# Attention probabilities turned on chip: permuted key columns and four placing DMAs per step

**Profile.** One profiled execution on the slowest core, in us unless ns is written; L12 is line 12 of the kernel. 1 busy time (PEld: TensorE's weight loads), 2 busy tenths in 40 slices (PEclk: granted clock), 3 DMA queues, 4 the chain that ended last, 5 costly groups with the idle time before them and its releaser, 6 DMA issues.

```text
span 1919.3 us, 27681 instructions
## 1 busy us (share of the span) xinstructions
PE 1308.6 (68%) x8456; PEld 897.9 (47%) x8456; DVE 953.7 (50%) x1701; ACT 708.4 (37%) x1597; POOL 574.8 (30%) x573
## 2 busy tenths in 40 slices
PE   5666656667656566686666666676665665899997
PEld 3444444446434344474444444554443444656564
DVE  7544444444444444554444455644444454366765
ACT  4333333333333333333333233433333333334443
POOL 2323333322323233323333333223232321133332
PEclk7777777779777777797778787887777777999999
DMA  6444444544444444444444444434444444121211
GB/s 184 117 127 115 129 115 129 142 106 122 109 130 114 130 114 128 111 121 114 121 115 129 115 129 117 127 99 111 132 112 133 111 129 101 50 89 50 100 50 66
DMA packets 178752, 217.94 MB, mean 114 GB/s; under 512 B 72944, under 2 KB 95600, under 8 KB 177520
## 3 DMA queue, kind: packets, MB, share of 16 engines
q1 hardware_dynamic: 177472, 216.56, 42.2%
q10 hardware_dynamic: 1200, 0.39, 0.1%
HBM read 23.99 MB, written 2.23 MB: 14 GB/s over the span
## 4 chain that ended last, share of the span: by engine, by line
SPq 61%; PE 19%; issue 10%; DVE 6%; ACT 4%; DMA 1%; POOL 0%; POOLq 0%; ACTq 0%; DVEq 0%
SPq L346 53%; SPq L333 4%; PE o_out L545 4%; PE o_out L695 2%; PE o_out L462 1%; PE rows L445 1%; ACT work L780 1%; SPq L316 1%; PE rows L446 1%; PE rows L447 1%; PE rows L503 1%; PE proj_bank L462 1%; DMA probsT<-work 1%; DVE neg_max L1143 1%; SPq L354 1%
## 5 line engine op out<-in xcount | busy, mean ns | idle before, releaser
L545 PE MATMUL o_out<-probsT,v_g 128*64 128x128 f32 (+1 forms) x3328 | 482.4, 473 | 536.5 <-DMA probsT<-work 257.4
L545 PEld LDWEIGHTS o_out<-probsT,v_g 128*64 128x64 f32 x3328 | 342.7, 211 | 662.5 <-issue 467.4
L1157 DVE STREAM_TRANSPOSE work<-work 128x768 f32<-128x768 f32 (+5 forms) x352 | 317.6, 930 | 378.7 <-DMA probsT<-work 368.0
L1143 DVE TENSOR_REDUCE neg_max<-rows 128x1 f32<-128x1024 f32 (+3 forms) x256 | 249.8, 1017 | 200.6 <-PE rows L506 200.5
L780 ACT ACTIVATE work<-rows,neg_max 128x1024 f32<-128x1024 f32 (+3 forms) x256 | 242.5, 951 | 248.6 <-DVE neg_max L1143 248.6
L989 POOL TENSOR_TENSOR turned<-turned,cf 128x512 f32<-128x512 f32 x92 | 100.6, 1094 | 585.7 <-DMA turned<-raw 585.7
L1186 DVE TENSOR_TENSOR attnT<-o_out,probsT 128x256 f32 (+1 forms) x128 | 54.1, 423 | 260.4 <-PE o_out L545 260.3
L1006 POOL COPY inv_wide<-inv_sum 128x256 f32<-128x256 f32 x128 | 51.0, 398 | 420.4 <-DVE inv_sum L1152 420.0
L763 ACT ACTIVATE qh<-roped 128x512 fp32r<-128x512 f32 x62 | 39.1, 631 | 340.8 <-POOL roped L1024 340.6
L754 ACT ACTIVATE raw<-proj_bank 128x512 f32<-128x512 f32 x92 | 54.6, 594 | 231.5 <-PE proj_bank L447 231.0
L780 ACT ACTIVATE work<-small,neg_max 128x128 f32<-128x128 f32 (+3 forms) x256 | 133.4, 536 | 0.0
(11 more groups left out here) (186 smaller groups left out, 2016.0 us busy)
## 6 DMA issues: line engine op xcount, KB each, us to landing
probsT<-work SPq DMA_DIRECT2D x2048, 64.0 KB, 2.0
turned<-raw SPq DMA_DIRECT2D x188, 128.0 KB, 2.1
kk<-kk SPq DMA_DIRECT2D x16, 512.0 KB, 3.0
kl<-kl SPq DMA_DIRECT2D x16, 512.0 KB, 3.7
v_g<-v_all SPq DMA_DIRECT2D x32, 256.0 KB, 3.1
probsT<-scratch SPq DMA_DIRECT2D x4, 2048.0 KB, 7.1
attnT<-scratch SPq DMA_DIRECT2D x4, 2048.0 KB, 7.0
slab_a<-w_qk SPq DMA_DIRECT2D x15, 256.0 KB, 2.6
```

The source lines that it names most:

```text
L545: ins = mm(dst.rearrange("p (k c i) -> p k c i", c=QUADS, i=QUAD), v_g[p][:, t, :], x, start=t == 0, stop=t == big_w - 1)
L1143: V.tensor_reduce(neg_max[:, s % 2, h:h + 1], rows[h][:, 0:big_w * 128], AX_X, ALU.max, negate=True).then_inc(max_ready, 1)
L1157: return V.transpose(dst, probs[:, first * 128:end * 128].rearrange("p (k c i) -> p k c i", c=QUADS, i=QUAD))
```

**Old kernel.**

- time, median of 3 runs: 1922.01 us (1920.81 to 1925.49)
- profiled execution: its time / its span: 1921.49 us / 1919.3 us
- PE busy / granted clock, mean: 1308.6 us (68%) / 0.816
- DVE busy: 953.7 us (50%)
- ACT busy: 708.4 us (37%)
- POOL busy: 574.8 us (30%)
- DMAs that place turned blocks: 2048, 64 KB each, 2.0 us from issue to landing

**Computes.**

```python
for b in range(4):                              # S = 1024 tokens, 128 wide; 4 key/value heads x 4 query heads, D = 64
    h = layernorm(x[b])
    q, k, v = h @ Wq, h @ Wk, h @ Wv            # rotary embedding on q and k
    p = softmax(q @ k.T / 8 + causal_mask)      # per query head, 1024 x 1024, lower triangle
    x[b] += layernorm((p @ v) @ Wo)
# then: linear, SwiGLU, gate with top 4 of 8 experts and a shared expert, linear, SwiGLU, layernorm, residual add
```

**Change tried.** Within each tile of 128 keys, the key columns are written in another order, by the copy and the subtraction that make the two parts of the rotated keys, and the mask of the diagonal block follows that order. One DMA then takes a quarter of the source partitions and spreads it over all 128 target partitions: 4 per step instead of 16. VectorE turns all 18 blocks; TensorE turns the inverse sums alone, and ScalarE copies 256 columns instead of 512. The gate's small tiles move into a work buffer.

```diff
-BY_PE = 2
-BY_DVE = BLOCKS - BY_PE
-FOLD_DMAS = QUADS * QUADS
+FOLDS = 3
...
+def key_order(x):
+    return x.rearrange("p (t j c) -> p t c j", j=QUAD, c=QUADS)
+def key_slots(x):
+    return x.rearrange("p (t c j) -> p t c j", j=QUAD, c=QUADS)
...
             def move_folds(b, g, s):
-                src, dst = (x.rearrange("p (c k i) -> p c k i", c=QUADS, i=QUAD) for x in (folded[s % 2], probsT[:, s % 2, :]))
-                sp.wait_ge(big_folded, 2 * step_index(b, g, s) + 2)
+                dst = probsT[:, s % 2, :].rearrange("p (a x) -> p a x", a=QUADS)
+                src = folded[s % 2].rearrange("p (c x) -> p c x", c=QUADS)
+                sp.wait_ge(fold_done, FOLDS * step_index(b, g, s) + FOLDS)
                 sp.sem_inc(spacer, 1)
-                if s % STEPS_P:
-                    sp.wait_ge(small_folded, small_folds(b, g, s))
-                    sp.sem_inc(spacer, 1)
                 sp.wait_ge(pv_done, step_index(b, g, s) + 1)
                 for a in range(QUADS):
-                    for c in range(QUADS):
-                        sp.dma_start(dst[QUAD * c:QUAD * c + QUAD, a, SLOTS - BY_DVE:SLOTS, :],
-                                     src[QUAD * a:QUAD * a + QUAD, c, :, :]).then_inc(fold_in[s % 2], 16)
+                    sp.dma_start(dst[:, a, 2 * QUAD:], src[QUAD * a:QUAD * a + QUAD, :, :]).then_inc(fold_in[s % 2], 16)
...
-                pe.wait_ge(exp_done, 4 * sigma + 8)
-                for q in range(BY_PE):
-                    nc.tensor.transpose(proj_bank[:, q * 128:q * 128 + 128], probs[:, q * 128:q * 128 + 128], ident)
                 pe.wait_ge(sum_spread, sigma + 1)
...
-                dst = kk[0] if k < 2 else qh[0 if k < PROJ_A else 1]
-                A(dst[:, cols], roped[:, k % 2, :], ACT.Copy).then_inc(rope_high, 1)
+                if k < 2:
+                    A(key_slots(kk[0][:, cols]), key_order(roped[:, k % 2, :]), ACT.Copy).then_inc(rope_high, 1)
+                else:
+                    A(qh[0 if k < PROJ_A else 1][:, cols], roped[:, k % 2, :], ACT.Copy).then_inc(rope_high, 1)
...
             def exponentials(b, g, s, big, depth):
                 if big and depth:
-                    g1, s1 = earlier(g, s, 1)
-                    act.wait_ge(big_folded, 2 * sigma)
-                    if s1 % STEPS_P:
-                        act.wait_ge(small_folded, small_folds(b, g1, s1))
-                if not big:
-                    act.wait_ge(turn_full, sigma + 2)
+                    act.wait_ge(fold_done, FOLDS * sigma)
...
-                P.tensor_tensor(low[:, cols], roped[:, k % 2, :], high[:, cols], ALU.subtract).then_inc(rope_low, 1)
+                if k < 2:
+                    P.tensor_tensor(key_slots(kl[0][:, cols]), key_order(roped[:, k % 2, :]), key_slots(kk[0][:, cols]),
+                                    ALU.subtract).then_inc(rope_low, 1)
+                else:
+                    P.tensor_tensor(ql[p][:, cols], roped[:, k % 2, :], qh[p][:, cols], ALU.subtract).then_inc(rope_low, 1)
...
             def fold_small(b, g, s):
-                n = s % STEPS_P
-                if n:
-                    fold(s, BY_PE, 2 * widths(n)[0]).then_inc(small_folded, 1)
+                fold(s, 0, 2 * widths(s % STEPS_P)[0])
...
-    cb[:, C_TRIQ:C_TRIQ + 128] = np.where(at[None, :] > at[:, None], MASKED, 0.0)
+    key_at = at.reshape(QUAD, QUADS).T.reshape(-1)
+    cb[:, C_TRIQ:C_TRIQ + 128] = np.where(key_at[None, :] > at[:, None], MASKED, 0.0)
```

More of the change, by code:

```diff
@@ L69, in block_at @@
     return 2 * small_w + h * big_w if big else h * small_w
[L72 to L79, removed]
 def fold_landed(b, g, s):
-    return 16 * FOLD_DMAS * ((b * HKV + g) * (STEPS_G // 2) + s // 2 + 1)
+    return 16 * QUADS * ((b * HKV + g) * (STEPS_G // 2) + s // 2 + 1)
 def half_of(k):
@@ L167, in build @@
         roped = sb("roped", [128, 2, HALF])
-        work = sb("work", [128, (BLOCKS + 2 * BY_DVE) * 128])
-        probs = work[:, 0:BLOCKS * 128]
-        folded = [work[:, (BLOCKS + i * BY_DVE) * 128:(BLOCKS + i * BY_DVE + BY_DVE) * 128] for i in range(2)]
+        work = sb("work", [128, 3 * BLOCKS * 128])
+        probs, *folded = [work[:, i * BLOCKS * 128:(i + 1) * BLOCKS * 128] for i in range(3)]
         probsT = sb("probsT", [128, 2, SLOTS * 128])
@@ L179, in build @@
         cb_raw = attnT[:, 2:4, :, :].rearrange("p s a t -> p (s a t)")[:, 0:C_BF]
-        ninth = [work[:, n * HALF:n * HALF + HALF] for n in range(9)]
+        ninth = [work[:, n * HALF:n * HALF + HALF] for n in range(10)]
         x2T = [raw[:, n, :] for n in range(2)]
@@ L207, in build @@
         first_turned = [turned[:, 0, :], turned[:, 1, :], ninth[7], ninth[8]]
-        gz = sb("gz", [128, CT, NE])
-        gex = sb("gex", [128, CT, NE])
+        gz, gex, grank = (ninth[9][:, n * 32:n * 32 + 32].rearrange("p (t e) -> p t e", e=NE) for n in range(3))
+        gw, gsum = ninth[9][:, 96:128], ninth[9][:, 128:128 + CT]
         gcmp, geq = (ninth[8][:, n * 256:n * 256 + 256].rearrange("p (t e j) -> p t e j", e=NE, j=NE) for n in range(2))
-        grank = sb("grank", [128, CT, NE])
-        gw = sb("gw", [128, NE * CT])
-        gsum = sb("gsum", [128, CT])
         rows = [ctx.enter_context(nc.psum_tensor(f"rows{h}", [128, S], F32)) for h in range(2)]
@@ L240, in build @@
         turn_full, turn_kept, pv_done, o_kept = map(sem, ("turn_full", "turn_kept", "pv_done", "o_kept"))
-        big_folded, small_folded = map(sem, ("big_folded", "small_folded"))
+        fold_done = sem("fold_done")
         fold_in = [sem(f"fold_in{i}") for i in range(2)]
@@ L506, in score_rows, with turn_sums @@
                     mm(dst[h][:, tile:tile + 128], identb, tri_q, start=False, stop=True).then_inc(rows_full, 1)
-            def turn_probs(b, g, s, at_last):
+            def turn_sums(b, g, s, at_last):
                 sigma = step_index(b, g, s)
@@ L522, in turn_probs @@
                     inv = inv_wide[:, s % 2, 2 - 2 * big:4 - 2 * big, :].rearrange("p h d -> p (h d)")
-                    ins = nc.tensor.transpose(proj_bank[:, (BY_PE + big) * 128:(BY_PE + big) * 128 + 128], inv, ident)
+                    ins = nc.tensor.transpose(proj_bank[:, big * 128:big * 128 + 128], inv, ident)
                 ins.then_inc(turn_full, 1)
@@ L538, in outputs @@
                     for h in range(2):
-                        at = slot_of(block_at(n, 1, h) + t)
+                        at = 2 + block_at(n, 1, h) + t
                         if t < small_w:
-                            gap = at - slot_of(block_at(n, 0, h) + t)
+                            gap = block_at(n, 1, h) - block_at(n, 0, h)
                             x, dst = blocks[:, at - gap:at + 1:gap, :, :], o_out[64 * h:64 * h + 64, 0:256]
@@ L557, in step @@
                 if depth > 0:
-                    turn_probs(b, *earlier(g, s, 1), last and s > 2)
+                    turn_sums(b, *earlier(g, s, 1), last and s > 2)
                 if depth > 1:
@@ L611, in _ @@
             outputs(B - 1, HKV - 1, STEPS_G - 2)
-            turn_probs(B - 1, HKV - 1, STEPS_G - 1, True)
+            turn_sums(B - 1, HKV - 1, STEPS_G - 1, True)
             outputs(B - 1, HKV - 1, STEPS_G - 1)
@@ L785, in keep_turned @@
                 sigma = step_index(b, g, s)
-                dst = probsT[:, s % 2, :].rearrange("p (c k i) -> p k c i", c=QUADS, i=QUAD)[:, 0:BY_PE + 2, :, :]
+                dst = probsT[:, s % 2, :].rearrange("p (c k i) -> p k c i", c=QUADS, i=QUAD)[:, 0:2, :, :]
                 act.wait_ge(turn_full, sigma + 3)
@@ L789, in keep_turned @@
                 act.wait_ge(o_kept, sigma + 1)
-                A(dst, proj_bank[:, :].rearrange("p (k c i) -> p k c i", c=QUADS, i=QUAD), ACT.Copy).then_inc(turn_kept, 1)
+                A(dst, proj_bank[:, 0:256].rearrange("p (k c i) -> p k c i", c=QUADS, i=QUAD), ACT.Copy).then_inc(turn_kept, 1)
             def inverse_deviations(n, first, end):
@@ L873, in _ @@
                 act.wait_ge(rope_sum, k + 1 + ROPES_G)
-                A((kk[0] if k < 2 else qh[0])[:, cols], first_roped[k], ACT.Copy).then_inc(rope_high, 1)
+                if k < 2:
+                    A(key_slots(kk[0][:, cols]), key_order(first_roped[k]), ACT.Copy).then_inc(rope_high, 1)
+                else:
+                    A(qh[0][:, cols], first_roped[k], ACT.Copy).then_inc(rope_high, 1)
             for b in range(B):
@@ L995, in keep_low @@
                 p = 0 if k < PROJ_A else 1
-                high, low = (kk[0], kl[0]) if k < 2 else (qh[p], ql[p])
                 pool.wait_ge(rope_high, rope_index(b, g, k) + 1)
-                P.tensor_tensor(low[:, cols], roped[:, k % 2, :], high[:, cols], ALU.subtract).then_inc(rope_low, 1)
+                if k < 2:
+                    P.tensor_tensor(key_slots(kl[0][:, cols]), key_order(roped[:, k % 2, :]), key_slots(kk[0][:, cols]),
+                                    ALU.subtract).then_inc(rope_low, 1)
+                else:
```

(23 more changed lines are left out.)

**Forecast.** SyncE's issuing of 16 DMAs a step was taken to bound the attention stretch, TensorE next. 128 steps x (11.75 - 7.8) us = 506 us saved, 1922 - 506 = 1416 us, range 1335 to 1515 us.

**Effect.** Change in run time: -27.0%.

| | before | after |
|---|---|---|
| time, median | 1922.08 us (4 runs) | 1404.07 us (1400.71 to 1405.95, 4 runs) |
| ratio after / before | | 0.7301, 95% interval 0.7283 to 0.7319 |
| profiled execution: its time / its span | | 1402.58 us / 1400.6 us |
| PE busy / granted clock, mean | 1308.6 us / 0.816 | 1118.7 us / 0.929 |
| DVE busy | 953.7 us | 975.8 us |

What follows compares the result with a forecast made beforehand.

Steps and rivals of the forecast that it cites:

- a step fall from 11.75 to 7.8 us: Attention stretch, 128 steps: each step's time falls from 11.75 to 7.8 us, saving 506 us.
- pair swaps: On SyncE's queue: a 128 KB swap took 0.58 us; with swaps the next batch starts 11.75 us later.
- an issue does not grow with size: SyncE's queue: 256 KB load issued in 0.70 us, 128 KB swap in 0.58; four folds cost about 2.8 us a step.
- TensorE bounds next: Attention stretch after the change: TensorE, busy 7.7 us per 11.75 us step at clock 0.80, sets a 7.8 us step.
- its row: Profile row for TensorE in the attention stretch: busy 261.67 of 400 us, or 7.7 us per 11.75 us step.
- a gain of clock: TensorE in the attention stretch gains clock above 0.80 if it waits less; 0.98 was seen in the last stretch.
- VectorE's turning of two more blocks: VectorE in each attention step: turning two more blocks adds some 0.3 us a step.
- The permuted key writes: Writes of the keys in permuted order: they touch few instructions and lie off the path.
- ScalarE's copy of turned blocks: ScalarE in each attention step: its copy of turned blocks halves.
- The saving of TensorE's two transposes: TensorE in each attention step: losing two transposes takes some 0.3 us off it.
- The rival to the forecast: SyncE's queue: issues grow with packets, four DMAs cost the old 10 us, total about 1940 us; chance of slower 0.02.

**Why the prediction was right on the time, and where a step failed.**

The forecast was 1416 us, and 1404.07 us were measured. The main cause is the one named: SyncE issued 16 DMAs a step to place the turned blocks, 0.59 us each at the median, and that filled its queue and paced every step. SyncE's share of the chain of waits fell from 61% to 13%. With nothing but 16 issues put back into the changed kernel it took 1908.7 us; with nothing but the merge into 4 put into the kernel before it took 1329.87 us. Both ways round the issue count carries the gain; the rest of the change is no rival.

The forecast let a step fall from 11.75 to 7.8 us. From first to last placing DMA the mean step was 12.57 us before and 8.44 us after, with the work between batches in both. The difference, 4.13 us, is close to the forecast 3.95 us, so the sum met the time, though not by its own mechanism alone, as said below. The 11.75 us was also misread: what stood between the two batches it came from were two slab loads of 0.71 and 0.70 us, and no pair swaps.

The forecast said that an issue does not grow with size, so that four cost SyncE 2.8 us a step and it leaves the path. That held for the first two issues of a step: 0.59 and 0.60 us at the median, at 288 KB and 128 packets each. The third and fourth took 1.53 and 1.82 us, a step's four 4.7 us in all, and SyncE kept 13% of the chain. With 56% of the bytes and the same number of packets the third and fourth took 0.60 and 0.65 us. So the added time comes with the bytes under way and is no price of the number of packets. The Trainium skill ("DMA: Bandwidth & Descriptors", section "Anatomy of one DMA") says of DMAs that GpSimd issues that many descriptors can be emitted before an added cost shows. The first two issues of a step agree, though they are SyncE's.

The step that failed is that TensorE bounds next. The sum priced the placing DMAs as issues and put their transport, the time that their bytes are under way, at nothing. After the change the DMA engines were 79% busy in the attention stretch, 46% before, and a placing DMA took 5.2 us to land, 2.0 us before. From a step's first placing issue to the last landing it took 8.6 us at the median, beside a mean step of 8.44 us. With 56% of the placed bytes that fell to 5.1 us and the kernel took 1314.65 us, 89 us less, with the same instructions on TensorE. So the changed kernel waits for the transport of placed blocks beside TensorE.

That the forecast time was nevertheless met is in part luck: TensorE cost less than I took from its row, which made room for the transport that I had left out. TensorE's busy time in the attention stretch, per step, was 1044.69 / 128 = 8.2 us at a granted clock of 0.79 before and 853.77 / 128 = 6.7 us at 0.92 after. I had named a gain of clock but given it no size. TensorE had idled 536.5 us ahead of the products with the values before and 171.5 us after, and those products shrank from 482.4 to 339.2 us busy.

The Trainium skill has, in "DMA: Bandwidth & Descriptors", section "Anatomy of one DMA", a fit for DMAs that GpSimd issues: 2.0 us plus the bytes over 436 GB/s. By that fit, as an estimate, a DMA of 288 KB would land after 2.7 us. This case's trace of SyncE's DMAs differs: 5.2 us at the median, in batches of four. Leaving out 65.5 MB of the placed bytes took 316 us off the time that the packets kept all 16 engines, which is 207 GB/s. The measurement decides.

The small terms: VectorE's turning of two more blocks added 355.8 - 317.6 = 38 us to it, the forecast 0.3 us a step; leaving them out of VectorE's work in seven steps of eight gave 1401.45 us, within the scatter, so no cost of it shows in the time. The permuted key writes made ScalarE's copy take 1131 ns instead of 636, and with plain keys the kernel took 1398.7 us, within the scatter too. ScalarE's copy of turned blocks went from 591 to 379 ns, where the forecast had it halve.

The saving of TensorE's two transposes was counted as a gain. It is a trade: the two blocks have to be moved by DMA instead. With four DMAs a step, moving 16 blocks instead of 18 in seven steps of eight gave 1349.37 us, 55 us less; the merge alone, with TensorE still turning those two, was 74 us faster than the whole change. Moving 16 blocks makes the packets 2048 B instead of 2304 B as well. No run takes bytes and packet size apart, but by the trace a placing packet kept its engine 0.072 ns a byte with 16 blocks and 0.074 with 18, which points to the bytes.

The rival to the forecast, that an issue grows with its packets and takes the gain back, so that the kernel takes about 1940 us, fell: in the first two issues of a step 128 packets cost 0.59 and 0.60 us, and 32 packets had cost 0.59 us before.

**What to carry to other kernels.**

Where the chain of waits lies on a queue that issues DMAs, count its issues and multiply by their time: here merging them was worth nearly the whole difference, until transport took over. Price the bytes in the same sum as the issues: DMA engines that are 46% busy in steps of 12.6 us have 5.8 us of work a step, and that fills most of a step of 8 us. Once transport counts, a block that TensorE turns can be cheaper than one that goes by DMA, as here (1329.87 us against 1404.07 us), and the fewest DMAs need not be best: eight a step (1365.06 us) beat four (1404.07 us) with the same bytes.

**What was not expected of the hardware.**

In the changed kernel with 16, 8 and 4 placing DMAs a step the same bytes took the DMA engines longer the fewer and larger the DMAs were. With 18 blocks a step, 16 DMAs took 0.431 x 1906.8 = 822 us of all 16 engines, 8 DMAs 0.669 x 1361.5 = 911 us, and 4 DMAs 0.676 x 1400.6 = 947 us, for 233 MB each. The rows of the queue, of the kernels with 16 and then with 8 DMAs a step (packets, MB, share of 16 engines' span):

```profile
q1 hardware_dynamic: 177472, 233.34, 43.1%
```

```profile
q1 hardware_dynamic: 161088, 233.27, 66.9%
```

The totals count 16 packets more for each DMA; the trace has them at 4 B. The difference lies in the placing packets. Those of 2304 B took 137 ns on average with 16 DMAs a step, 161 ns with 8 and 170 ns with 4, though half of them took at most 98, 93 and 93 ns, and the rest longer, up to several times as long with 8 and 4. The packets of 2048 B, all of other DMAs, took 86 to 88 ns in all three. Steps of 8 us put more traffic side by side than steps of 12 us, so the first number is not at the same load; between 8 and 4 DMAs the faster kernel used less engine time. What holds the slow packets up was not tried.
